# A linear-attention and expert kernel: the engines' order in a loop step laid out anew, weight loads made conditional

## The chip, the cores and the metric

The kernel runs on one core of a Trainium2 chip. The metric is the time of one execution on the device in microseconds. The kernel before was timed three times.

## The reference, cut to what matters

The input is 32 x 256 tokens of 128 numbers. All weights are float32.

```python
xn = layernorm(x)
# gated linear attention, 16 heads of 8; the state S runs over a sequence's 256 tokens
q, k, v = silu(xn @ Wq.T), silu(xn @ Wk.T), silu(xn @ Wv.T)
f = log_sigmoid(xn @ Wf.T);  k = k / max(norm(k), 1e-12)      # per head
S = exp(f) * S + k[:, None] * v[None, :];  o = q @ S          # for each token
o = layernorm(o * sigmoid(xn @ Wg1.T @ Wg2.T)) * ln_w @ Wo.T
# 8 experts, the best 2 of each token, weighted by a softmax
h = xn @ W0[e] + b0[e];  g = silu(xn @ W1[e] + b1[e])
y = (h * g) @ W2[e] + b2[e]
out = x + o + sum(weight * y over the token's two experts)
```

## The kernel before, in words

A first part (up to about 200 us) normalizes the rows, keeps them transposed as a high and a low part for three-product float32 matmuls, routes the tokens, splits the expert weights into `w_dram` and writes keys and norms to DRAM. The change touches it in one place only, where DVE makes `expert_of` (line 1053).

The second part is a loop whose steps u = 0 to 16 do two things at once. One is a unit of 512 tokens of attention: 8 rounds v = 0 to 7 on DVE, each `kv_product`, `scan` and `query_state` on 128x512 tiles, whose results PE sums by `collect_four` into `o_ps`; then `gate_o`, the transposes `turn_outputs` (line 1401), statistics, the product with `wo_c` (`output_product`, line 1407) and ScalarE's `scale_outputs` into `attn`. These last steps belong to the unit before. The other is two blocks (b = 2u and 2u + 1) of 512 rows of one expert each: in chunks c = 0 to 3, which are the same v, PE makes two products `g_ps` and `h_ps` (`up`), ScalarE `gate` (line 772), DVE `hide` (line 1087); in the next block's chunk 1, `down` (lines 1370 and 1372) makes the rows from `hidden`, and ScalarE's `scale_rows` (line 781) writes them to `y_rows`, of which there are two. There are 36 blocks here: 17 steps, and one more pair of blocks behind them in a loop of its own, without attention.

GpSimd (POOL) does nothing in the second part but issue transfers, in an order written out by hand: `gather` (line 603) fetches a block's rows in four indirect DMAs of 128 rows, two blocks ahead; `scatter` (line 615) adds the block's results to `out` in four; `add_attention` (line 623) adds a unit's `attn` to `out`. All that add to `out` must not overlap, so each `scatter` and each `add_attention` first waits until everything issued before it that adds has landed (`y_out`, `attention_added`). Per step the order is: `add_attention`, `gather(b+2)`, `attention_added`, `scatter(b-1)`, `gather(b+3)`, `scatter(b)`. At the end stand `add_attention(15)` and the last scatter.

SP loads each block's weights (`load_up` 1024 KB at line 479, `load_down` 256 KB and two small ones at lines 483 to 485), the unit's values copied to all partitions in 8 loads of 256 KB into `v_wide` (line 506), and keys and norms (lines 498 and 501). `misc_ps` is one PSUM bank that several products take in turn, in an order that `misc_at` numbers.

## Time and profile before

| | us |
|---|---|
| median of 3 runs | 836.51 (834.0 to 840.83) |
| the profiled execution | 831.39 |
| its span, first to last instruction | 829.7 |
| PE busy (matmuls) | 615.3 (74%) |
| DVE busy | 596.6 (72%) |
| POOL busy | 498.0 (60%) |
| ACT busy | 360.2 (43%) |

Transfers move 151.54 MB over the span; TensorE's granted clock is 0.895 of its full 2.4 GHz in the mean. The busy times are shares of the whole span, with the first part in it. For the loop one must take a stretch of it, and add to an engine's busy time what stands between its instructions: an engine that issues transfers is not counted as busy while it goes from one to the next.

### The profile page before, as it was taken

To read this page: it belongs to the slowest core of one execution; us is meant where nothing else is said; L and a number is where in the kernel's file an instruction comes from. 1 tells how busy PE (TensorE), PEld (TensorE's weight loads), DVE (VectorE), ACT (ScalarE), POOL (GpSimd) and SP (SyncE) were. 2 spreads that over 40 slices of the span, in tenths; PEclk is the share of its full clock that TensorE was granted. 3 is DMA by queue.
4 is the path that set the end of the run, shared out by engine and by line. 5 is a ranking of instruction groups with operands and counts; after the bars stand their busy time and mean duration, and the time that the engine had idled before them with its cause. 6 is when DMAs were issued, how large, how long until landed. Compare 5 with 4: busy or idle time off the path is not lost. (4 is left out here: it accounts for less than half of the span.)

```text
span 829.7 us, 13090 instructions
## 1 busy us (share of the span) xinstructions
PE 615.3 (74%) x3363; PEld 457.1 (55%) x3364; DVE 596.6 (72%) x1089; ACT 360.2 (43%) x812; POOL 498.0 (60%) x352
## 2 busy tenths in 40 slices
PE   4345666553799879989888778797988878878950
PEld 3223422222577757767566656576866656656840
DVE  7555489681889978898798885878888879773310
ACT  3232447661325444643445434355354543542520
POOL 2323500003268777677777868778777786787884
PEclk9995669895799979999999998889999999999895
DMA  4267529615798877797787886859788687665543
GB/s 125 91 227 253 186 95 289 218 38 153 228 263 214 210 217 183 189 283 168 190 220 180 240 209 142 234 123 274 162 212 232 158 240 192 136 155 130 128 85 31
DMA packets 102780, 151.54 MB, mean 183 GB/s; under 512 B 16610, under 2 KB 62804, under 8 KB 96852
## 3 DMA queue, kind: packets, MB, share of 16 engines
q1 hardware_dynamic: 64084, 118.45, 45.9%
q0 software_dynamic: 34048, 24.24, 20.2%
q10 hardware_dynamic: 4608, 8.39, 2.7%
q8 instruction: 16, 0.26, 0.1%
q14 instruction: 24, 0.20, 0.1%
HBM read 115.10 MB, written 40.13 MB: 187 GB/s over the span
## 5 line engine op out<-in xcount | busy, mean ns | idle before, releaser
L615 POOL DMA_INDIRECT out_rows<-y_rows,tokens_out x144 | 262.2, 1821 | 59.4 <-issue 40.2
L603 POOL DMA_INDIRECT slot_rows<-xn_dram,tokens_in x152 | 178.8, 1176 | 156.2 <-issue 135.8
L772 ACT ACTIVATE gated<-psum,bias_cur 128x512 f32<-128x512 f32 x144 | 99.2, 689 | 224.4 <-PE psum L1221 223.8
L1372 PE MATMUL psum<-w_cur,hidden 128*128 128x128 f32 x1152 | 157.4, 292 | 0.0
L1116 DVE TENSOR_TENSOR_SCAN state<-decay,kv 128x512 f32<-128x512 f32 x128 | 156.1, 1219 | 0.1
L1087 DVE SCALAR_TENSOR_TENSOR hidden<-psum,bias_cur,gated 128x512 f32<-128x512 f32 x144 | 106.3, 738 | 63.2 <-ACT gated L772 56.2
L1372 PEld LDWEIGHTS psum<-w_cur,hidden 128*128 128x128 f32 x1152 | 148.7, 202 | 0.1
L1219 PE MATMUL psum<-xs_hi,w_cur 128*128 128x512 f32 x288 | 125.4, 436 | 5.6 <-issue 3.5
L1220 PE MATMUL psum<-xs_lo,w_cur 128*128 128x512 f32 x288 | 116.2, 403 | 0.0
L1221 PE MATMUL psum<-xs_hi,w_cur 128*128 128x512 f32 x288 | 116.0, 403 | 0.0
L1107 DVE TENSOR_TENSOR kv<-v_wide,k_cur 128x512 f32<-128x512 f32 x128 | 87.6, 684 | 4.9 <-DVE k_cur L1099 2.4
L1125 DVE TENSOR_TENSOR q_state<-state,q_s 128x512 f32<-128x512 f32 x128 | 87.4, 683 | 0.0
L1219 PEld LDWEIGHTS psum<-xs_hi,w_cur 128*128 128x128 f32 x288 | 55.9, 194 | 48.7 <-issue 35.8
L1370 PE MATMUL psum<-b_cur,pick 128*128 128x128 f32 x144 | 45.9, 319 | 47.1 <-DVE hidden L1087 47.1
L1221 PEld LDWEIGHTS psum<-xs_hi,w_cur 128*128 128x128 f32 x288 | 55.6, 193 | 13.7
L1220 PEld LDWEIGHTS psum<-xs_lo,w_cur 128*128 128x128 f32 x288 | 56.4, 196 | 9.3
L1370 PEld LDWEIGHTS psum<-b_cur,pick 128*128 128x128 f32 x144 | 28.8, 200 | 58.8 <-DVE hidden L1087 31.1
L1219 PE MATMUL psum<-x_hi,proj_hi 128*128 128x512 f32 (+1 forms) x96 | 53.1, 553 | 10.8 <-SPq L514 9.4
L1254 PE MATMUL psum<-ident,xn_all 128*128 128x128 f32 x64 | 17.5, 429 | 51.7 <-DVE xn_all L374 51.7
L1350 PE MATMUL psum<-ident,slot_rows 128*128 128x128 f32 x148 | 26.2, 306 | 36.0 <-DMA slot_rows<-xn_dram,tokens_in 36.0
L561 POOL TENSOR_TENSOR w_cur<-w_raw,w_cur 128x1024 fp32r<-128x1024 f32 x8 | 18.7, 2345 | 53.6 <-ACT w_cur L683 53.6
L623 POOL DMA_DIRECT2D out_rows<-attn x16 | 22.1, 1384 | 44.3 <-DMA out_rows<-y_rows,tokens_out 31.5
(149 smaller groups left out, 883.0 us busy)
## 6 DMA issues: line engine op xcount, KB each, us to landing
w_cur<-w_dram SPq DMA_DIRECT2D x37, 1024.0 KB
v_wide<-v_dram SPq DMA_DIRECT2D x128, 256.0 KB, 5.4
w_cur<-in_w SPq DMA_DIRECT2D x37, 256.0 KB
w_dram<-w_cur SPq DMA_DIRECT2D x8, 1024.0 KB, 4.9
xn_dram<-xn_all SPq DMA_DIRECT2D x16, 272.0 KB, 5.0
x_rows<-in_x SPq DMA_DIRECT2D x16, 256.0 KB, 3.1
w_raw<-in_w SPq DMA_DIRECT2D x16, 256.0 KB, 5.3
k_dram<-k_cur ACTq DMA_DIRECT2D x16, 256.0 KB, 2.3
```

The source lines that it names most:

```text
L603: pool.indirect_dma_start(slot_rows[:, q, s], None, xn_dram, bass.IndirectOffsetOnAxis(tokens_in[:, q, s:s + 1], 0)).then_inc(rows_in[q], 16)
L615: pool.indirect_dma_start(out, bass.IndirectOffsetOnAxis(tokens_out[:, q, s:s + 1], 0), y_rows[:, q, s], None, compute_op=ALU.add).then_in ...
L772: act.activation(gated[:, c % 2], g_ps[c][:, :], ACT.Silu, bias=bias_cur[:, q, HC + c:HC + c + 1]).then_inc(gated_ready, 1)
L1087: dve.scalar_tensor_tensor(out=hidden[:, q, c], in0=h_ps[c][:, :], scalar=bias_cur[:, q, c:c + 1], in1=gated[:, c % 2], op0=add, op1=mul). ...
L1107: dve.tensor_tensor(kv[:, v % 2], v_wide[:, v], k_cur[:, par], mul).then_inc(kv_ready, 1)
L1116: dve.tensor_tensor_scan(state[:, v % 2], decay[:, par], kv[:, v % 2], 0.0, mul, add).then_inc(state_ready, 1)
L1125: dve.tensor_tensor(q_state[:, v], state[:, v % 2], q_s[:, par], mul).then_inc(qs_ready, 1)
L1219: pe.matmul(out_ps, w_h, x_h, start=True, stop=False)
L1220: pe.matmul(out_ps, w_h, x_l, start=False, stop=False)
L1221: return pe.matmul(out_ps, w_l, x_h, start=False, stop=True)
L1370: pe.matmul(rows_ps, pick2[:], b2_cur[:, q], start=True, stop=False)
L1372: ins = pe.matmul(rows_ps, hidden[:, q, c, P * s:P * s + P], w2_cur[:, q, c], start=False, stop=(c == HC - 1))
```

## The change

It moves work between and within the steps:

- POOL's step is now `gather(b+2)`, `scatter(b-2)`, half of `gather(b+3)`, `add_attention(u-2)`, the other half, `attention_added`, `scatter(b-1)`. The scatters come one block later. The last `add_attention` stands before the last loop, and two scatters follow that loop.
- The tail of a unit's outputs goes over two steps: the first `collect_four` at v = 0 of the next step, the second at v = 3, `gate_o` at 4, `turn_outputs` at 6 (into `o_ps` itself), statistics at 7, the square root at v = 0 and the reciprocal at v = 1 of the step after, the product with `wo_c` and `scale_outputs` at v = 3.
- The projection for the gate is made in the unit's own step at v = 4 rather than a step ahead; the others move too.
- On PE `up` comes before `down`, and `down` goes in two halves, in chunks 1 and 2; the bias is added by one product of 512 columns instead of four of 128. The transposes of the gathered rows follow in chunk 2 rather than 1. ScalarE copies them in chunk 3, before its gate, and scales the rows there after it.
- The loads of `w_cur` and `w2_cur` have a condition: they are skipped where the expert is that of two blocks before, whose weights are still in the same buffer. The small ones are always made.

```diff
-MISC_V, MISC_F, MISC_Q, MISC_TURN, MISC_G, MISC_WO = range(MISC)
+MISC = 5
+MISC_V, MISC_WO, MISC_F, MISC_G, MISC_Q = range(MISC)
...
+            def reloaded(b):
+                return sp.value_load(reload[0:1, bass.ds(b, 1)], min_val=0, max_val=1)
...
             def load_up(b, q):
-                e = expert_load(b)
-                sp.dma_start(w_cur[:, q].bitcast(F32), one(w_dram, e)).then_inc(w_in[q], 16)
-                return e
-            def load_down(b, q, e):
-                sp.dma_start(w2_cur[:, q].rearrange("p c d -> p (c d)"), one(w2, e)).then_inc(w2_in[q], 16)
+                e, new = expert_load(b), reloaded(b)
+                sp.dma_start(w_cur[:, q].bitcast(F32), one(w_dram, e), cond=new).then_inc(w_in[q], 16)
+                return e, new
+            def load_down(b, q, loaded):
+                e, new = loaded
+                sp.dma_start(w2_cur[:, q].rearrange("p c d -> p (c d)"), one(w2, e), cond=new).then_inc(w2_in[q], 16)
                 sp.dma_start(b2_cur[0:2, q].bitcast(F32), one(b2_dram, e)).then_inc(w2_in[q], 16)
                 sp.dma_start(bias_cur[:, q], one(biases, e)).then_inc(w2_in[q], 16)
...
-            def gather(b, q):
+            def gather_begin(b, q):
...
-                for s in range(SUBS):
+                gather_subs(q, 0, SUBS // 2)
+            def gather_rest(q):
+                gather_subs(q, SUBS // 2, SUBS)
+            def gather(b, q):
+                gather_begin(b, q)
+                gather_rest(q)
+            def gather_subs(q, first, end):
+                for s in range(first, end):
...
             def step(u, par, k, first, full, more):
                 b = 2 * u
+                gather(b + 2, 0)
+                if not first:
+                    scatter(b - 2, 0)
+                gather_begin(b + 3, 1)
                 if exists(u - 2):
                     add_attention(u - 2, par, b - 1)
-                gather(b + 2, 0)
+                gather_rest(1)
                 if exists(u - 2):
                     attention_added(u - 2)
                 if not first:
                     scatter(b - 1, 1)
-                gather(b + 3, 1)
-                scatter(b, 0)
...
+            add_attention(UNITS - 1, 1, 2 * UNITS)
+            attention_added(UNITS - 1)
             with pool.Fori(UNITS + 1, pairs) as j:
                 gather(2 * j + 2, 0)
+                scatter(2 * j - 2, 0)
+                gather(2 * j + 3, 1)
                 scatter(2 * j - 1, 1)
-                gather(2 * j + 3, 1)
-                scatter(2 * j, 0)
             last = last_pair(pool)
-            add_attention(UNITS - 1, 1, 2 * last + 1)
-            attention_added(UNITS - 1)
+            scatter(2 * last, 0)
             scatter(2 * last + 1, 1)
...
+            def expert_part(b, q, c, u, first):
+                if c == 3:
+                    slot_high_part(b + 1, 1 - q)
+                gate(b, q, c, u)
+                if c == 0:
+                    slot_tokens(b + 2, q)
+                if c == 3:
+                    if not first:
+                        scale_rows(b - 1, 1 - q)
+                    slot_weights(b + 1, 1 - q, u + q)
             def step(u, par, k, first, full, more):
                 for v in range(HD):
...
+                    expert_part(2 * u + v // HC, v // HC, v % HC, u, first and v < HC)
                     if more:
-                        if v == 1:
+                        if v == 0:
                             values(u + 1, 1 - par)
-                        if v == 2:
+                        if v == 4:
                             decays(u + 1, 1 - par)
+                        if v == 7:
+                            queries(u + 1, 1 - par)
+                    if v == 4 and full:
+                        gates(u, par)
+                    if exists(u - 2):
+                        if v == 0:
+                            std_of_o(u - 2)
                         if v == 3:
-                            queries(u + 1, 1 - par)
+                            scale_outputs(u - 2, par)
+                    if not full:
                         if v == 5:
-                            gates(u + 1, 1 - par)
-                    if v == 6 and not first:
-                        std_of_o(u - 1)
...
-            gates(0, 0)
...
-            step_done(dve.tensor_scalar(expert_of[:], expert_f[:], float(E - 1), None, ALU.min))
+            step_done(dve.tensor_scalar(expert_f[:], expert_f[:], float(E - 1), None, ALU.min))
+            step_done(dve.tensor_copy(expert_of[:], expert_f[:]))
+            step_done(dve.memset(reload[:, 0:2], 1))
+            step_done(dve.tensor_tensor(reload[:, 2:SLOT_BLOCKS], expert_f[:, 2:SLOT_BLOCKS],
+                                        expert_f[:, 0:SLOT_BLOCKS - 2], ALU.not_equal))
...
             def block_part(b, q, c, first):
-                if c == 3:
-                    xs_low_part(b + 1, 1 - q)
                 if c > 0:
                     hide(b, q, c - 1)
                 elif not first:
...
+                    if exists(u - 2) and v == 1:
+                        inverse_std_o(u - 2)
                     if not first:
-                        if v == 2:
+                        if v == (4 if full else 2):
                             gate_o(u - 1, 1 - par)
-                        if v == 5:
+                        if v == (7 if full else 4):
                             statistics_o(u - 1)
                             means_o(u - 1)
-                        if v == 7:
-                            inverse_std_o(u - 1)
+                    if not full and v == 6:
+                        inverse_std_o(u - 1)
...
-            def down(b, q, k):
+            def down_begin(b, q, k):
                 pe.wait_ge(hidden_ready, HC * b + HC)
                 wait(pe, y_ready, b)
                 pe.wait_ge(w2_in[q], 48 * k + 48)
-                for s in range(SUBS):
+                pe.matmul(y_ps.rearrange("p (s d) -> p s d", s=SUBS), pick2[:],
+                          b2_cur[:, q].unsqueeze(1).broadcast_to([P, SUBS, D]), start=True, stop=False)
+                down_subs(q, 0, SUBS // 2)
+            def down_rest(q):
+                down_subs(q, SUBS // 2, SUBS).then_inc(down_done, 1)
+            def down_subs(q, first, end):
+                for s in range(first, end):
                     rows_ps = y_ps[:, D * s:D * s + D]
-                    pe.matmul(rows_ps, pick2[:], b2_cur[:, q], start=True, stop=False)
                     for c in range(HC):
                         ins = pe.matmul(rows_ps, hidden[:, q, c, P * s:P * s + P], w2_cur[:, q, c],
-                                        start=False, stop=(c == HC - 1))
-                ins.then_inc(down_done, 1)
+                                        start=False, stop=(s == SUBS - 1 and c == HC - 1))
+                return ins
...
             def turn_outputs(u):
                 pe.wait_ge(o_ready, u + 1)
-                pe.wait_ge(misc_read, misc_at(u, MISC_TURN))
                 for j in range(UT):
-                    ins = pe.transpose(misc_ps[:, D * j:D * j + D], o_s[:, P * j:P * j + P], ident[:])
-                ins.then_inc(misc_done, 1)
+                    ins = pe.transpose(o_ps[:, D * j:D * j + D], o_s[:, P * j:P * j + P], ident[:])
+                ins.then_inc(o_turned, 1)
...
             def block_part(u, q, c, first):
                 b = 2 * u + q
+                up(b, q, c, u)
                 if c == 1 and not first:
-                    down(b - 1, 1 - q, u if q else u - 1)
-                up(b, q, c, u)
-                if c == 1:
+                    down_begin(b - 1, 1 - q, u if q else u - 1)
+                if c == 2:
+                    if not first:
+                        down_rest(1 - q)
                     turn_slots(b + 1, 1 - q, u + q)
             def step(u, par, k, first, full, more):
                 for v in range(HD):
-                    q, c = v // HC, v % HC
-                    block_part(u, q, c, first and q == 0)
-                    if more:
-                        if 1 <= v < 4:
-                            project(u + 1, (V, F, Q)[v - 1], (MISC_V, MISC_F, MISC_Q)[v - 1])
-                        if v == 5:
-                            project(u + 1, G, MISC_G)
...
-                    if not first:
-                        if v == 1:
-                            collect_four(u - 1, 1 - par, 1)
-                        if v == 4:
-                            turn_outputs(u - 1)
-                        if v == 7:
+                    if v == 4 and more:
+                        project(u + 1, F, MISC_F)
+                    block_part(u, v // HC, v % HC, first and v < HC)
+                    if v == 0:
+                        if more:
+                            project(u + 1, V, MISC_V)
...
+                        if not first:
+                            collect_four(u - 1, 1 - par, 0)
+                    if v == (3 if full else 1) and not first:
+                        collect_four(u - 1, 1 - par, 1)
+                    if v == 3:
+                        if exists(u - 2):
+                            output_product(u - 2)
...
+                    if v == 4:
...
+                        if full:
+                            project(u, G, MISC_G)
...
+                    if v == (6 if full else 3) and not first:
+                        turn_outputs(u - 1)
+                    if v == 7:
+                        if more:
+                            project(u + 1, Q, MISC_Q)
...
                             output_product(u - 1)
...
-                    if v == 5 and full:
-                        collect_four(u, par, 0)
...
-            project(0, G, MISC_G)
...
             last = last_pair(pe)
-            down(2 * last + 1, 1, last)
+            down_begin(2 * last + 1, 1, last)
+            down_rest(1)
```

## Rows read from the trace of the kernel before

**Rows 1.** Windows: busy us of PE, PEld, DVE, ACT, POOL; clock, DMA, GB/s.
```profile
280.90:758.10 477.20, 405.99 (x2366) 314.86 (x2364) 389.09 (x652) 221.20 (x522) 361.72 (x238) 0.95 0.77 194
```

**Rows 2.** POOL groups, 280.9 to 758.1 us: busy us, mean ns; idle before.
```profile
L615 POOL DMA_INDIRECT out_rows<-y_rows,tokens_out x112 | 207.5, 1852 | 41.7 <-issue 31.1 <-DMA out_rows<-y_rows,tokens_out 4.1 <-DMA out_rows<-attn 3.7
L603 POOL DMA_INDIRECT slot_rows<-xn_dram,tokens_in x112 | 134.9, 1204 | 34.1 <-issue 33.1 <-DMA out_rows<-attn 0.6 <-DMA out_rows<-y_rows,tokens_out 0.3
L623 POOL DMA_DIRECT2D out_rows<-attn x14 | 19.4, 1384 | 39.8 <-DMA out_rows<-y_rows,tokens_out 29.2 <-issue 10.6
```

**Rows 3.** Timeline of POOL, one step (start, duration, idle before it).
```profile
450.54 1.38 POOL L623 DMA_DIRECT2D out_rows<-attn  x1 [2.71 <-DMA out_rows<-y_rows,tokens_out]
452.23 2.09 POOL L603 DMA_INDIRECT slot_rows<-xn_dram,tokens_in  x1 [0.30 <-issue]
454.62 2.59 POOL L603 DMA_INDIRECT slot_rows<-xn_dram,tokens_in  x1 [0.30 <-issue]
457.51 0.95 POOL L603 DMA_INDIRECT slot_rows<-xn_dram,tokens_in  x1 [0.30 <-issue]
...
486.40 1.39 POOL L623 DMA_DIRECT2D out_rows<-attn  x1 [3.19 <-DMA out_rows<-y_rows,tokens_out]
```

**Rows 4.** Waits from 280.9 to 758.1 us (total, times, longest).
```profile
PEld psum L1350 <- DMA slot_rows<-xn_dram,tokens_in: 35.5, 13, 5.9
```

**Rows 5.** Timeline of PE: the first product of `down` in two blocks.
```profile
256.97 0.33 PE L1370 MATMUL psum<-b_cur,pick 128*128 128x128 f32 x1 [0.61 <-DVE hidden L1087]
...
272.06 0.33 PE L1370 MATMUL psum<-b_cur,pick 128*128 128x128 f32 x1 [1.99 <-DVE hidden L1087]
```

**Rows 6.** The page's part 5: the bias product.
```profile
L1370 PE MATMUL psum<-b_cur,pick 128*128 128x128 f32 x144 | 45.9, 319 | 47.1 <-DVE hidden L1087 47.1
```

**Rows 7.** The page's part 6: the large weight load.
```profile
w_cur<-w_dram SPq DMA_DIRECT2D x37, 1024.0 KB
```

**Rows 8.** Landing of the attn store: all; at 692.39; at 556.59 and 812.48.
```profile
DMA to landing us min/median/max: 4.4/6.3/8.9
...
DMA to landing us min/median/max: 8.1/8.1/8.1
...
DMA to landing us min/median/max: 4.4/4.4/4.4
```

**Rows 9.** Timelines of POOL and SP around these stores.
```profile
556.59 1.38 POOL L623 DMA_DIRECT2D out_rows<-attn  x1 [3.39 <-DMA out_rows<-y_rows,tokens_out]
...
557.96 2.94 SPq L506 DMA_DIRECT2D v_wide<-v_dram  x4
...
691.12 2.94 SPq L506 DMA_DIRECT2D v_wide<-v_dram  x4
...
692.39 1.38 POOL L623 DMA_DIRECT2D out_rows<-attn  x1 [2.64 <-DMA out_rows<-y_rows,tokens_out]
...
701.37 1.63 POOL L615 DMA_INDIRECT out_rows<-y_rows,tokens_out  x1 [2.13 <-DMA out_rows<-attn]
```

**Rows 10.** Timeline of POOL at the end.
```profile
808.60 1.55 POOL L615 DMA_INDIRECT out_rows<-y_rows,tokens_out  x1 [0.30 <-issue]
812.48 1.38 POOL L623 DMA_DIRECT2D out_rows<-attn  x1 [2.32 <-DMA out_rows<-y_rows,tokens_out]
817.74 1.65 POOL L615 DMA_INDIRECT out_rows<-y_rows,tokens_out  x1 [3.88 <-DMA out_rows<-attn]
```

**Rows 11.** Timeline of ScalarE ahead of the first block.
```profile
209.75 0.60 ACT L815 ACTIVATE gate_t<-psum 128x512 f32<-128x512 f32 x1 [1.74 <-PE psum L1221]
```

**Rows 12.** Timeline of DVE beside the gathers of group 3.
```profile
452.21 1.22 DVE L1116 TENSOR_TENSOR_SCAN state<-decay,kv 128x512 f32<-128x512 f32 x1
...
455.19 1.22 DVE L1116 TENSOR_TENSOR_SCAN state<-decay,kv 128x512 f32<-128x512 f32 x1
```

**Rows 13.** POOL's busy time in two steps.
```profile
382.48:415.66 33.18, 24.24 (x17) 0.95 0.78 201
450.53:486.39 35.86, 27.80 (x17) 1.00 0.78 210
```

76 lines of the change are left out of this document (30 added, 46 removed).

## The prediction, made before the changed kernel was run

> **What bounds the kernel now.** I read the windows view first. In the steady stretch from 280.9 to 758.1 us, fourteen steps of 34.09 us each (477.2 / 14), no engine is full by its busy time: PE 406.0, DVE 389.1, POOL 361.7 of 477.2 us [rows 1]. That table hides what POOL does between its instructions. The groups of POOL's instructions show it: in those fourteen steps 112 scatters, 112 gathers and 14 accumulating stores of attn, 207.5 + 134.9 + 19.4 = 361.8 us busy, and 41.7 + 34.1 + 39.8 = 115.6 us idle ahead of them [rows 2]. Together that is 477.4 us: there is nothing else. Most of the idle time is the 0.30 us that stands ahead of every instruction in the timeline [rows 3], 238 x 0.30 = 71.4 us. What is left is 44.2 us of waits, 3.16 us per step, and by their releasers nearly all of it is for POOL's own transfers: 39.8 - 14 x 0.30 = 35.6 us ahead of the accumulating store, for the scatter just issued, and up to 4.1 + 3.7 = 7.8 us ahead of scatters, for scatters and stores; what other engines could have caused is 3 us at most in all [rows 2]. So a step is POOL's: 25.84 us busy + 17 x 0.30 = 5.10 + 3.16 of waits = 34.10.
>
> The other side of it stands with PE: its transposes of the gathered rows wait 35.5 us in 13 stretches for the gather's transfer [rows 4]. PE waits for POOL, not POOL for PE. And the two `down` products at 256.97 and 272.06 us [rows 5], before POOL has fallen behind, are 15.1 us apart: half a step, so the compute engines alone would walk at about 30.2 us a step. They have about 3.9 us of slack per step.
>
> **The change, part by part.** *PE.* The bias product goes from four 128-column products per block to one of 512 columns. The four cost 4 x 0.319 = 1.28 us [rows 6]; even if the wide one were free that is 2.6 us per step, and it lies behind POOL. The halves of `down`, the outputs' transposes in `o_ps` instead of `misc_ps`, the product with `wo_c` a step later and DVE's new order are all in the same place. I cost them at nothing; the cover is the 3.9 us of slack, and if they cost more than that, POOL's cover is gone and each further microsecond is paid 15 times.
>
> *DVE's routing.* Three more small operations (copy, memset, not_equal) once, beside PE's table products that DVE waits for next: nothing, at most 1 us.
>
> *SP.* One load of 1024 KB and one of 256 KB per block become conditional; the larger is issued 37 times [rows 7]. A block whose expert is that of two blocks before needs none. With 8 experts in order, each change of expert costs at most two loads: 2 + 7 x 2 = 16 of 37 are left, 21 x 1.31 = 27 MB less of 151.5 MB. No wait for `w_cur` or `w2_cur` is seen on PE, so the loads themselves are hidden; what they may give is a quieter HBM for the transfers that POOL waits for.
>
> *POOL.* This is where the time is decided. Per step it issues the same 8 gathers, 8 scatters and 1 accumulating store; only their order is new. Before: store, 4 gathers, (store landed), 4 scatters, 4 gathers, 4 scatters, and the store waits at once for these. After: 4 gathers, 4 scatters, 2 gathers, store, 2 gathers, (store landed), 4 scatters.
> (a) The wait ahead of the store: the last scatter ends and the store starts 39.8 / 14 = 2.84 us later [rows 2]. Now two gathers lie between: 2 x (1.204 + 0.30) = 3.01 us. So 2.54 us of waits fall to about 0.2 (kept for the late ones; 3.19 us idle was seen [rows 3]).
> (b) The wait behind the store: it was covered by four gathers, 1.38 + 0.30 + 6.02 = 7.7 us, now by two, 1.38 + 0.30 + 3.01 = 4.69 us. The store lands 4.4 to 8.9 us after issue, median 6.3 [rows 8]; and where it was late, landing at 692.39 + 8.1 = 700.49, the scatter started at 701.37, 0.88 later [rows 8, 9]. So the new wait is landing + 0.88 - 4.69: with 6.3 it is 2.5 us, with 4.4 it is 0.6, with 8.1 it is 4.3.
> Which landing? The same store landed in 4.4 us when the four 256 KB loads of `v_wide` were issued 1.4 us behind it, and in 8.1 us when they were issued 1.3 us ahead [rows 8, 9]. After the change the store stands some 17 us into POOL's step (four gathers 6.0, four scatters 4 x 2.15 = 8.6, two gathers 3.0), nearly on the second group of `v_wide` loads by my reading of the semaphores, so nothing excludes either end. I take 6.1 us, the median less a little for the missing weight loads: a wait of 2.3 us.
> (c) The rest, 3.16 - 2.54 = 0.62, of which 3.7 / 14 = 0.26 was (b) before; 0.4 stays.
> New waits per step 0.2 + 2.3 + 0.4 = 2.9, against 3.16: 0.26 less, over 15 steps -3.9 us.
> (d) The end. Before, POOL's last items are four scatters, store, four scatters, with waits of 2.3 and 3.9 us [rows 10]. After, both waits of the last store come earlier but stay, and the scatters of the last two blocks follow the block before with nothing between: two new waits of about 2.3 - 0.3 = 2.0 us: +4.0.
> (e) The start. ScalarE's `gate_t` at 209.75 us, with 1.74 us of waiting ahead of it, drops out ahead of the first block [rows 11], up to 2.3 us earlier; but POOL has one order more in which it can run out of work while compute sets the pace (it gets its first scatter a block later). I take 0, between -2 and +3.
> (f) POOL's busy time beside DVE. A gather took 2.09 us at 452.23 beside a scan that began at 452.21, and 2.59 us at 454.62 beside one that ended at 456.41, where an undisturbed one takes 0.95 [rows 3, 12]. DVE does the same operations as before, so I leave the sum at 25.84 us; its bounds are two steps as they were, 24.24 and 27.80 us busy [rows 13].
> The Trainium skill ("SBUF — State Buffer", "SBUF: two separate sides") has it that VectorE and GpSimd share one SBUF port pair as an exclusive lock, held for a whole instruction, which a VectorE operation with two SBUF inputs takes too; by that rule the time goes with how the two engines fall beside each other, which is the case of (f), and the trace agrees.
>
> The sum: -3.9 + 4.0 + 0 = +0.1 us on the profiled execution's 831.4 us (span 829.7 and 1.7 around it). That execution lies 5.1 us under the median of the three timed runs, 836.5, against which the change is timed: **836 us**.
>
> **The rivals.** *Quiet landings (faster).* If the weight loads were what made the store late, it lands in about 5.0 us: the wait (b) is 1.2, the step's waits 0.1 + 1.2 + 0.3 = 1.6, and 15 x (1.6 - 3.16) + 4 = -19 us: 817. At the quietest, 4.4 us, it is 15 x (1.0 - 3.16) + 4 - 2 = -30: 806. For it: 4.4 us at 812.5 us, when no load is left [rows 8, 10]. Against it: the landing of 8.1 us fell beside `v_wide` loads, which stay.
> The Trainium skill ("DMA: Bandwidth & Descriptors", "Anatomy of one DMA — SWDGE (gpsimd) path") gives a DMA of GpSimd about 2.0 us and its bytes at 436 GB/s; for 256 KB that would be an estimated 2.6 us and no wait (b) at all; the trace's 4.4 us at the quietest speaks against it.
>
> *The store lands among the `v_wide` loads (slower).* One mechanism, place (b): with 8.1 us the wait is 4.3, the step's 4.9, and 15 x (4.9 - 3.16) + 4 = +30: 867; with 7.3 us it is 3.5 and 4.1, +18: 855. It decides, that is costs over 8 us in all, from a landing of about 6.7 us (15 x 0.34 = 5 and the 4 of (d)). For it: store and loads meet, as worked out above, and the two gathers ahead of the store are in its queue. Against it: 1.25 MB less in more than half of the blocks.
>
> *POOL beside DVE otherwise.* With every step like the lighter one of [rows 13], 14 x (24.24 - 25.84) = -22 us, 814; like the heavier, 14 x (27.80 - 25.84) = +27, 864. Only a new fixed phase of the two engines would do this.
>
> *Compute becomes the pace.* `scale_rows` of a block needs the scatter of two blocks before it landed, and that scatter now comes one block later in POOL's order. So ScalarE will wait there, in place of PE at the gathered rows. While the walk of 30.2 us plus what the new order adds stays under 34.1 that costs nothing; at 35 us it costs 15 x 0.9 = 14, and 4: 854.
>
> *The loads are skipped and nothing follows.* That is in the forecast already.
>
> **How the numbers follow.** My forecast, about no change, 0.37. Quiet landings 0.28 and the light side of POOL beside DVE 0.07: faster. The late store 0.17, the heavy side 0.06, compute 0.05: slower. The forecast's own range, with a landing from 5.5 to 6.7 us, is 15 x 0.6 = 9 us to either side, 828 to 845. The whole range leaves out the quietest landing and the late one of 8.1 us, a tenth on each side: 813 to 857. Measurements of this kernel can tell about 1% from no change: faster by over 1% 0.35, within 1% 0.37, slower by over 1% 0.28.
>
> **What would show it.** POOL's groups in the same stretch: the idle time ahead of the store falls from 2.84 to under 0.6 us each, that ahead of the scatters rises by 2 to 2.5 us per step, released by the transfer out_rows<-attn; the sum of POOL's waits is near 3 us per step and its busy time near 25.8. PE's wait for the gathered rows goes down, and ScalarE waits ahead of y_rows for out_rows. SP's queue moves some 27 MB less. At the end two waits of 2.3 us stand ahead of the last two groups of scatters. I am wrong if POOL shows long waits for ScalarE or PE (then compute is the pace), if the store lands below 5 us or above 7 us in most steps, or if POOL's busy time per step leaves 25 to 26.7 us.

## The result and the profile after

| | before | after |
|---|---|---|
| median of 20 runs each, us | 832.99 (823.14 to 846.34) | 842.13 (833.89 to 853.65) |
| ratio, 95% interval | | 1.0156 (1.0125 to 1.0188) |
| profiled execution, us | 831.39 | 846.85 |
| its span, us | 829.7 | 845.0 |

The forecast was 836, no change. The change costs 9.1 us by the medians, 15.3 us by the two profiled executions; that of the changed kernel lies 4.7 us above its median. The ratios here and below leave out, for each kernel, the slow executions, those more than 1.5% above its fastest, and so are not quite the quotients of the medians. Timed once more later, the same pair gave 1.0047 (0.9986 to 1.0108), an interval that holds no change, so the size of the loss differs from timing to timing, and one profile of each kernel is not enough. Three of the changed kernel and two of the kernel before are used below.

The page's part 1 of the changed kernel, which answers to the table before (busy us, share, instructions):

```profile
PE 602.0 (71%) x3256; PEld 447.3 (53%) x3256; DVE 593.2 (70%) x1092; ACT 371.2 (44%) x812; POOL 514.6 (61%) x352
```

PE has 13 us less, DVE 3 less, and POOL, with the same 312 transfers, 16.6 us more (498.0 before). GpSimd's groups over fourteen steps of the changed kernel, 294.0 to 773.3 us, which answer to [rows 2] (a 113th gather at the edge is in them):

```profile
L630 POOL DMA_INDIRECT out_rows<-y_rows,tokens_out x112 | 213.3, 1904 | 70.1 <-DMA out_rows<-attn 39.9 <-issue 27.4 <-ACT tokens_in L808 1.5
L618 POOL DMA_INDIRECT slot_rows<-xn_dram,tokens_in x113 | 139.1, 1231 | 34.4 <-issue 33.8 <-DMA out_rows<-y_rows,tokens_out 0.3 <-ACT weight_cur L781 0.3
L638 POOL DMA_DIRECT2D out_rows<-attn x14 | 20.4, 1460 | 3.4 <-DMA out_rows<-y_rows,tokens_out 2.1 <-issue 1.3
```

The idle time moved as forecast: ahead of the stores 39.8 -> 3.4 us, ahead of the scatters 41.7 -> 70.1, of which 39.9 is for the landing of the attn store. What was not forecast stands left of the bar: a scatter takes 1904 ns in place of 1852, a gather 1231 in place of 1204.

Two sums of GpSimd's timeline are used from here on. **Stretch**: its busy time less about what the same instructions take with nothing beside them (gather 0.968, scatter 1.583, store 1.38 us, so 21.79 us a step). **Waits**: the time between its instructions less 0.30 us each; of fourteen steps they are those from the wait ahead of the first store up to, and without, the one ahead of the fifteenth. A transfer's **landing** is the time from its issue to its arrival. From the first gather to the end of the last scatter (312 instructions):

| us | before | after |
|---|---|---|
| busy | 462.9 | 479.6 |
| of it stretch | 65.7 | 82.4 |
| 311 gaps of 0.30 | 93.3 | 93.3 |
| waits: start, 14 steps, end | 23.4 + 44.3 + 7.7 = 75.4 | 24.4 + 36.2 + 13.7 = 74.2 |
| sum | 631.6 | 647.1 |

The waits are what they were (-1.2). All of this pair's loss, +16.7 of +15.5, is stretch. By all five profiles (below) the waits fell by 14.5 us and the stretch grew by 17.3.

TensorE was granted a lower clock in the changed kernel's fourteen steps, 0.92 of full speed in place of 0.95 (columns as in [rows 1]; the clock stands behind POOL's busy time):

```profile
294.01:773.32 479.31, 389.61 (x2240) 301.72 (x2239) 372.60 (x640) 228.50 (x513) 371.79 (x239) 0.92 0.66 144
```

It is not the loss itself, as GpSimd's idle time for other engines is under 2 us in the groups above; no run shows whether it had a part in where the engines' work falls.

Where the stretch arises shows in the windows of two steps in a row, the later one first:

```profile
507.74:542.89 35.15, 22.34 (x109) 15.79 (x110) 20.25 (x29) 13.99 (x32) 24.26 (x17) 0.76 0.69 171
470.16:507.74 37.58, 33.50 (x203) 26.57 (x201) 33.97 (x64) 18.84 (x43) 30.95 (x18) 1.00 0.60 129
```

In the later step DVE is busy for 20 of 35 us, in the one before it for 34 of 37.6: the compute engines catch up in one and stall in the next. In the busy step POOL takes 30.95 us for what takes it 24.26 in the other. Such a burst in POOL's timeline:

```profile
414.38 3.23 POOL L618 DMA_INDIRECT slot_rows<-xn_dram,tokens_in  x1 [0.30 <-issue]
...
421.47 3.34 POOL L630 DMA_INDIRECT out_rows<-y_rows,tokens_out  x1 [0.30 <-issue]
```

and in DVE's:

```profile
414.40 0.69 DVE L1142 TENSOR_TENSOR q_state<-state,q_s 128x512 f32<-128x512 f32 x1
415.00 0.69 DVE L1124 TENSOR_TENSOR kv<-v_wide,k_cur 128x512 f32<-128x512 f32 x1
415.60 1.22 DVE L1133 TENSOR_TENSOR_SCAN state<-decay,kv 128x512 f32<-128x512 f32 x1
...
420.95 0.69 DVE L1142 TENSOR_TENSOR q_state<-state,q_s 128x512 f32<-128x512 f32 x1
421.55 0.69 DVE L1124 TENSOR_TENSOR kv<-v_wide,k_cur 128x512 f32<-128x512 f32 x1
422.15 1.23 DVE L1133 TENSOR_TENSOR_SCAN state<-decay,kv 128x512 f32<-128x512 f32 x1
```

Three DVE operations with both inputs in SBUF follow each other without a gap, and a gather of 0.97 us takes 3.23, a scatter of 1.58 takes 3.34. The Trainium skill ("SBUF — State Buffer", "Who interferes with whom") says that a DVE instruction with two SBUF inputs contends with a GpSimd instruction that reads SBUF, and that issue order decides which of two contending instructions blocks; the longer durations agree with the first. They do not show the second: the gather began at 414.38 and the DVE operation at 414.40, and it is the gather that is longer while DVE's 0.69 us is what it takes elsewhere.

The stall itself, in the waits from 280 to 760 us (total, times, longest):

```profile
PEld psum L1239 <- ACT attn L847: 65.9, 13, 11.1
ACT y_rows L799 <- DMA out_rows<-y_rows,tokens_out: 63.8, 13, 10.2
```

Neither was there before. ScalarE cannot refill `y_rows` until the scatters have read it, which now come a block later; `scale_outputs` stands behind that in ScalarE's queue, and PE's projection F waits for `misc_ps`, which `scale_outputs` reads. PE's wait for gathered rows [rows 4] is down from 35.5 to 1.4 us.

POOL's timeline where the store landed late, and at the end (answers to [rows 9] and [rows 10]):

```profile
507.75 1.43 POOL L638 DMA_DIRECT2D out_rows<-attn  x1 [0.52 <-issue]
...
518.65 1.63 POOL L630 DMA_INDIRECT out_rows<-y_rows,tokens_out  x1 [6.00 <-DMA out_rows<-attn]
...
823.84 1.56 POOL L630 DMA_INDIRECT out_rows<-y_rows,tokens_out  x1 [2.63 <-DMA out_rows<-y_rows,tokens_out]
...
833.59 1.56 POOL L630 DMA_INDIRECT out_rows<-y_rows,tokens_out  x1 [2.59 <-DMA out_rows<-y_rows,tokens_out]
```

The page's part 3, SP's queue:

```profile
q1 hardware_dynamic: 58036, 90.92, 35.7%
```

It moved 118.45 MB before: 27.5 MB less, 21 x 1.31. Of the 37 large weight loads 21 are skipped.

### The profile page after: what moved, and what is told of

Read it like the earlier page. It is cut to its first block and busy times, and to the rows that moved or that the text cites. A ratio compares the mean times of both kernels' runs of the same rounds, so it can differ in the third digit from the quotient of the medians.

```text
span 845.0 us, 13035 instructions
## 1 busy us (share of the span) xinstructions
PE 602.0 (71%) x3256; PEld 447.3 (53%) x3256; DVE 593.2 (70%) x1092; ACT 371.2 (44%) x812; POOL 514.6 (61%) x352
## 5 line engine op out<-in xcount | busy, mean ns | idle before, releaser
L630 POOL DMA_INDIRECT out_rows<-y_rows,tokens_out x144 | 267.6, 1858 | 86.8 <-DMA out_rows<-attn 42.6
L618 POOL DMA_INDIRECT slot_rows<-xn_dram,tokens_in x152 | 188.8, 1242 | 166.3 <-issue 140.6
L1400 PEld LDWEIGHTS psum<-w_cur,hidden 128*128 128x128 f32 x1152 | 142.2, 195 | 6.1
L1400 PE MATMUL psum<-w_cur,hidden 128*128 128x128 f32 x1152 | 142.4, 278 | 0.0
L1239 PE MATMUL psum<-xs_hi,w_cur 128*128 128x512 f32 x288 | 128.5, 446 | 16.8 <-ACT gated L790 6.6
L1239 PE MATMUL psum<-x_hi,proj_hi 128*128 128x512 f32 (+1 forms) x96 | 55.2, 575 | 92.9 <-ACT attn L847 63.4
L1241 PE MATMUL psum<-xs_hi,w_cur 128*128 128x512 f32 x288 | 117.9, 410 | 0.0
L1239 PEld LDWEIGHTS psum<-x_hi,proj_hi 128*128 128x128 f32 x96 | 22.3, 232 | 117.5 <-ACT attn L847 65.9
L1239 PEld LDWEIGHTS psum<-xs_hi,w_cur 128*128 128x128 f32 x288 | 57.6, 200 | 45.6 <-issue 18.3
L799 ACT ACTIVATE y_rows<-psum,weight_cur 128x128 f32<-128x128 f32 x144 | 41.0, 370 | 91.2 <-DMA out_rows<-y_rows,tokens_out 91.2
L1241 PEld LDWEIGHTS psum<-xs_hi,w_cur 128*128 128x128 f32 x288 | 57.3, 199 | 14.5
L773 ACT ACTIVATE xs_hi<-psum 128x512 fp32r<-128x512 f32 x37 | 22.2, 600 | 86.7 <-PE psum L1370 86.7
L1096 DVE TENSOR_TENSOR xs_lo<-psum,xs_hi 128x512 fp32r<-128x512 f32 x37 | 25.5, 688 | 34.6 <-ACT xs_hi L773 34.5
```

The source lines that it names most:

```text
L618: pool.indirect_dma_start(slot_rows[:, q, s], None, xn_dram, bass.IndirectOffsetOnAxis(tokens_in[:, q, s:s + 1], 0)).then_inc(rows_in[q], 16)
L630: pool.indirect_dma_start(out, bass.IndirectOffsetOnAxis(tokens_out[:, q, s:s + 1], 0), y_rows[:, q, s], None, compute_op=ALU.add).then_in ...
L799: act.activation(y_rows[:, q, s], y_ps[:, D * s:D * s + D], ACT.Copy, scale=weight_cur[:, q, s:s + 1])
L1239: pe.matmul(out_ps, w_h, x_h, start=True, stop=False)
L1241: return pe.matmul(out_ps, w_l, x_h, start=False, stop=True)
L1400: ins = pe.matmul(rows_ps, hidden[:, q, c, P * s:P * s + P], w2_cur[:, q, c], start=False, stop=(s == SUBS - 1 and c == HC - 1))
```

## The experiments

Each ratio is against the kernel before on the same chip. Stretch and waits are sums over the 14 steps between attn stores, from one profile each, and a profile is of one execution: a_pool_old's lies 11.2 us above the median of its kernel, those of a_vthin, a_242_y4 and b_242 by some 8 us, those of a_load_all, a_242 and a_242_tail by 5 to 6. The unaltered kernels themselves differ from execution to execution by up to 9.7 us in the stretch and 17.4 in the waits, so smaller differences are not read as effects.

| run | ratio | step | stretch | waits |
|---|---|---|---|---|
| before | | 34.09 | 56.5 | 44.3 |
| before_again | | 33.65 | 46.8 | 48.1 |
| after | 1.0156 | 34.24 | 66.7 | 36.2 |
| after_timed | 1.0047 | 33.15 | 65.0 | 22.7 |
| after_again | one run | 32.48 | 59.6 | 18.8 |
| b_thin | 0.9340 | 30.39 | 2.2 | 47.5 |
| a_thin | 0.9360 | 29.74 | 3.9 | 37.5 |
| b_skip | 0.9934 | 33.54 | 49.5 | 44.7 |
| a_load_all | 1.0089 | 33.89 | 77.7 | 19.6 |
| a_y4 | 1.0279 | 34.51 | 52.6 | 52.4 |
| a_pool_old | 1.0205 | 35.26 | 52.4 | 67.2 |
| b_pool_new | 1.0432 | 35.30 | 43.5 | 75.7 |
| a_vthin | 0.9986 | 33.59 | 78.7 | 13.8 |
| a_vthin_y4 | 1.0000 | 33.05 | 55.8 | 29.0 |
| b_242 | 1.0025 | 33.82 | 54.4 | 43.2 |
| b_pool_242 | 1.0131 | 34.00 | 60.6 | 38.2 |
| a_242 | 0.9769 | 31.76 | 61.5 | 6.7 |
| a_242_y4 | 0.9782 | 32.25 | 57.1 | 17.9 |
| a_242_tail | 0.9676 | 31.68 | 65.4 | 1.3 |
| a_242_tail_all | 0.9799 | 32.16 | 65.0 | 8.8 |

**Is it DVE that stretches GpSimd's instructions?** The same edit in both kernels:

```diff
-dve.tensor_tensor(kv[:, v % 2], v_wide[:, v], k_cur[:, par], mul)
+dve.tensor_tensor(kv[:, v % 2, 0:16], v_wide[:, v, 0:16], k_cur[:, par, 0:16], mul)
```

and so for the scan and the product with `q_s`. Both kernels thus leave out 496 of each unit's 512 tokens of the attention; `q_state` is set to zero once, so PE's work stays.

> The kernel before with kv_product, scan and query_state on 16 of 512 columns, so part of the attention is left out; the transfers and POOL's order are whole. Theory A (POOL's transfer instructions are held up by DVE's operations with two SBUF inputs): POOL's gathers and scatters fall from 1.20 and 1.85 us to about 0.97 and 1.58, a step from 34.1 to about 30 us, the kernel by some 55 to 70 us. Theory B (they are held up by the transfers in flight): they stay at 1.20 and 1.85, and the time falls by under 10 us.

> The changed kernel with the same three operations on 16 of 512 columns, part of the attention left out. Theory A (what the change lost is more overlap of POOL with a DVE that works in bursts): POOL's busy time per step is again near 21.8 us, as in the same experiment on the kernel before, and the difference of the two kernels shrinks from 13 us to the 4 us of the two waits at the end and 0 to 3 at the start: 4 to 7 us. Theory B (the difference is in the waits for the attn store or in the order): it stays at 10 to 15 us.

Measured: 777.68 us, 0.9340 (0.9285 to 0.9395), and 779.68 us, 0.9360 (0.9299 to 0.9421). GpSimd's groups in fourteen steps of b_thin:

```profile
L617 POOL DMA_INDIRECT out_rows<-y_rows,tokens_out x112 | 177.7, 1587 | 42.4 <-issue 31.2 <-DMA out_rows<-y_rows,tokens_out 9.6 <-DMA out_rows<-attn 1.0
L605 POOL DMA_INDIRECT slot_rows<-xn_dram,tokens_in x112 | 110.3, 985 | 34.1 <-issue 31.6 <-ACT tokens_out L786 1.5 <-DMA out_rows<-attn 0.6
```

A scatter is at 1587 ns, a gather at 985: with the three operations short, the stretch is gone (56.5 -> 2.2 and 66.7 -> 3.9 us), and 9 us between the kernels have become 2, less even than the 4 to 7 of theory A. It is these DVE operations that hold GpSimd up. Both kernels are some 6.5% faster without them, but the shorter DVE work is in that figure too (54.8 us for the kernel before, just under the 55 to 70 expected).

**The skipped loads.** In the changed kernel the condition is made always true; in the kernel before the condition alone is added.

```diff
-                    expert_f[:, 0:SLOT_BLOCKS - 2], ALU.not_equal)
+                    expert_f[:, 2:SLOT_BLOCKS], ALU.is_equal)
```

```diff
-sp.dma_start(w_cur[:, q].bitcast(F32), one(w_dram, e)).then_inc(w_in[q], 16)
+sp.dma_start(w_cur[:, q].bitcast(F32), one(w_dram, e), cond=new).then_inc(w_in[q], 16)
```

> The changed kernel with the condition always true: every block loads its weights. If the skipped loads gave anything, the attn store lands later (over 6.4 us in the mean) and this is 3 to 10 us slower than the changed kernel; if skipping is what made the change slower, it is faster than the changed kernel, near the kernel before.

> The kernel before with the conditional weight loads alone. If POOL's waits for landings depend on the weight loads: 2 to 8 us faster than before (waits per step from 3.16 to about 2.8). If loads are hidden and landings don't depend on them: same within 0.3%. If the condition costs: slower.

Measured: 1.0089 (1.0023 to 1.0156) with all loads made, against 1.0156 and 1.0047 with them skipped, so skipping brings the changed kernel nothing that shows, and is not clearly what makes it slower either; the store lands in 4.7 / 5.2 / 7.4 us (least, median, most) with all loads made, so its landing is not later either. The kernel before gains 0.7% by skipping, 0.9934 (0.9890 to 0.9978).

**Order of the compute engines against order of GpSimd.** Each is combined with the other's old half. a_pool_old is the changed kernel with GpSimd's step and end of before; b_pool_new is the kernel before with GpSimd's step and end of after, no load skipped. For a_pool_old:

```diff
-gather(b + 2, 0)
-scatter(b - 2, 0)
-gather_begin(b + 3, 1)
 add_attention(u - 2, par, b - 1)
-gather_rest(1)
+gather(b + 2, 0)
 attention_added(u - 2)
 scatter(b - 1, 1)
+gather(b + 3, 1)
+scatter(b, 0)
```

and the other way round for b_pool_new.

> The changed kernel (compute order, weight loads and all) with GpSimd's order of the kernel before, in the steps and at the end: store, four gathers, scatters, four gathers, scatters. Theory A: scatters come a block earlier again, so ScalarE no longer waits for y_rows and the stretch beside VectorE returns to about 4.0 us a step; the wait ahead of the store returns (2.5 us or more, as scale_outputs now sits later in the step), the wait behind it is under 0.5: step 33.8 to 34.3, ratio 0.997 to 1.010. Theory B (the compute order alone causes the stretch): the stretch stays at 4.6 to 5.0 us, and with 2.5 to 3 us of waits the ratio is 1.013 to 1.025. The first scatters come at about 240 us instead of 248 by both, and the two waits of 2.6 us at the end go.

> The kernel before with GpSimd's order of the change alone (steps and end); compute order and weight loads are those of before. It completes the square: new compute order with GpSimd's old one gave 1.0205, both new 1.0156. Theory A (the loss sits in GpSimd's order: a scatter group a block later, the landing of the store uncovered, two more waits at the end, three us at the start): first scatter at about 248 us, waits a step 2.6 to 3.2, mostly behind the store, ratio 1.005 to 1.020. Theory D (each half is bad with the other's old half only, as the new compute order finishes attn later in the step and the new GpSimd order wants it later): here attn is early, so the wait ahead of the store is 0 in every step, and the rest as in theory A. A ratio over 1.02 would say that the new compute order makes up for something of GpSimd's.

Measured: 1.0205 (1.0131 to 1.0279) and 1.0432 (1.0368 to 1.0497); with both new, 1.0156 and 1.0047. GpSimd's order alone is clearly worse than both halves together; the compute order alone is worse than their second timing, while its interval meets that of the first. In a_pool_old the wait ahead of the store is 4.5 us a step, partly for the scatters just issued and partly for `attn`, which comes later in the new compute order; the stretch is 52.4, or 3.7 a step, near its theory A, while the ratio is in the range of theory B, so neither holds as a whole. In b_pool_new, its scatters, and ScalarE's wait at `y_rows`:

```profile
L625 POOL DMA_INDIRECT out_rows<-y_rows,tokens_out x112 | 200.6, 1791 | 97.9 <-DMA out_rows<-attn 68.1 <-issue 28.3 <-ACT tokens_in L803 0.9
...
ACT y_rows L794 <- DMA out_rows<-y_rows,tokens_out: 53.4, 16, 5.8
```

68.1 us of idle time are for the store, landing (by the rows of its store) in 5.1 / 8.0 / 11.9 us; the waits are 5.4 us a step, where 2.6 to 3.2 were expected. So GpSimd's order alone is worth a clear loss, and the new compute order wins most of it back; that it does so in part by where SP's loads then fall beside the store is likely from the later landings here, but not tested. The ratio beyond 1.02 was named in the expectation as that case. The stretch here, 43.5 us, is the least of all runs with the whole attention, although ScalarE stalls at `y_rows` for 53.4 us: that stall by itself does not make the stretch.

**Does the stall at `y_rows` make the stretch?** Four buffers in place of two (`tokens_out` likewise, and the number of pairs of blocks, 18, is a constant):

```diff
-y_rows = sb("y_rows", [P, 2, SUBS, D], to=late)
+y_rows = sb("y_rows", [P, 4, SUBS, D], to=late)
-wait(act, y_out, 64 * (b - 1))
+wait(act, y_out, 64 * (b - 3))
```

> The changed kernel with four buffers of y_rows and tokens_out in place of two, so that ScalarE's scale_rows waits for the scatters of three blocks before, not of one (the number of pairs, 18 with these inputs, is a constant in this kernel). Theory A (the changed order makes ScalarE wait for the scatters to hand y_rows back; behind that stall the compute engines catch up in bursts in which VectorE's kv products and scans follow each other closely, and a burst stretches GpSimd's instructions): the wait of ScalarE ahead of y_rows (91.2 us in the sum of the changed kernel) goes to under 15 us, GpSimd's stretch beside VectorE goes from 4.8 us a step back to about 4.0, the step from 34.2 to about 33.5, and the time lands 8 to 12 us under the changed kernel, at 1.000 to 1.006 of the kernel before. Theory B (the bursts come from the new order of PE's and VectorE's work itself, not from y_rows): the wait goes, the stretch stays at 4.6 to 5.0 us a step, and the ratio stays at 1.013 to 1.019.

Measured: 846.93 us, 1.0279 (1.0220 to 1.0338). The waits of the other engines in it:

```profile
PEld psum L1370 <- DMA slot_rows<-xn_dram,tokens_in: 58.3, 15, 9.7
PEld psum L1239 <- ACT attn L848: 19.5, 13, 1.5
```

The wait at `y_rows` is gone, and the stretch fell to 52.6 us as theory A had it; the time went up all the same, against both theories. The stall is not gone but moved, to the gathered rows (58.3 us, where PE had 1.4 without this edit), and GpSimd's waits rose from 36.2 to 52.4.

**What makes the store land late?** From the second unit on the loads of `v_wide` bring 16 of 512 columns; DVE multiplies what the first unit left in the others, so the work is whole and the values are not.

```diff
-sp.dma_start(v_wide[:, v], rows...)
+sp.dma_start(v_wide[:, v, 0:16], rows[:, 0:16]...)
```

a_vthin_y4 has the four buffers of `y_rows` too.

> The changed kernel, but the loads of v_wide bring 16 of 512 columns from the second unit on (the values that VectorE multiplies are then in part those of the first unit; its work is as long as before). Theory A (the store lands late in every second step because the four 256 KB loads of v_wide lie in the DMA queues ahead of it): no landing over 5.5 us, mean 4.4 to 5.0 in place of 6.35; the wait behind the store falls from 2.55 to 0.6 to 1.2 us, the step from 34.2 by 1.0 to 2.0 us unless the stretch beside VectorE grows, ratio to the kernel before 0.985 to 1.000. Theory B (the store is late because GpSimd's own queue holds gathers and scatters ahead of it): landings stay at 6 us and over in every second step, ratio 1.012 to 1.019.

> The changed kernel with the thin loads of v_wide (16 of 512 columns from the second unit on: landing of the store 5.1 us, waits of GpSimd 13.8 us in 14 steps, but stretch beside VectorE 78.7 us) and four buffers of y_rows besides. Theory A (ScalarE's stall at y_rows bunches VectorE's work, and that stretches GpSimd's instructions): the stretch falls to 55 to 65 us in the 14 steps, the waits stay under 25, the ratio goes from 0.9986 to 0.970 to 0.985. Theory E (a seesaw: GpSimd's stretch grows by what its waits lose, y_rows has nothing to do with it): stretch 75 to 82 us, ratio 0.994 to 1.003. If the stretch falls and waits for gathered rows or landings take its place as before, 0.985 to 0.997 and neither alone explains it.

Measured: 0.9986 (0.9947 to 1.0025) and 1.0000 (0.9950 to 1.0050). In a_vthin the store lands in 4.6 / 5.0 / 5.9 us, and the waits fall from 36.2 to 13.8 us as theory A had it; the stretch rises from 66.7 to 78.7. Taking the stall at `y_rows` away besides brings the stretch to 55.8, inside theory A's figures, and the waits to 29.0, outside them: the time does not move, which is theory E's ratio without its stretch. And there the store lands late again, without `v_wide`. Two stores of a_vthin_y4 in POOL's timeline:

```profile
426.95 1.47 POOL L641 DMA_DIRECT2D out_rows<-attn  x1
...
462.88 1.47 POOL L641 DMA_DIRECT2D out_rows<-attn  x1
```

the large weight load beside each in SP's:

```profile
427.82 0.34 SPq L485 DMA_DIRECT2D w_cur<-w_dram  x1
...
463.91 0.10 SPq L485 DMA_DIRECT2D w_cur<-w_dram  x1
```

and the landing of the two stores, in the same order:

```profile
DMA to landing us min/median/max: 10.0/10.0/10.0
...
DMA to landing us min/median/max: 5.2/5.2/5.2
```

At 463.91 the 1024 KB weight load is skipped (0.10 us in SP's queue) and the store lands in 5.2 us; at 427.82 it is made (0.34 us), 0.9 us behind the store, and the store takes 10.0. In that profile the five stores with a made load between 1.2 us ahead and 0.9 behind took 9.0, 10.0, 9.9, 6.7 and 8.6 us, the seven with a skipped one within 2 us 4.9 to 6.0. A megabyte from SP close to the store delays it: here it is weights. That it is `v_wide` in the changed kernel is likely but less well shown: with its loads thin the latest of fourteen landings is 5.9 us, with them whole it is 10.0, 9.4 and 6.9 in the three profiles. The Trainium skill ("DMA: Bandwidth & Descriptors", "Queues, rings and completion order") says that each SDMA engine takes turns, packet by packet, between the queues it has work for; a store of 256 KB that lands later beside a megabyte agrees with it.

**Covering the landing.** The order "242": two gathers, scatters of block b-2, two gathers, store, four gathers, scatters of block b-1.

```diff
+gather_begin(b + 2, 0)
-gather(b + 2, 0)
 scatter(b - 2, 0)
-gather_begin(b + 3, 1)
+gather_rest(0)
 add_attention(u - 2, par, b - 1)
-gather_rest(1)
+gather(b + 3, 1)
 attention_added(u - 2)
 scatter(b - 1, 1)
```

a_242_y4 has the four buffers of `y_rows` besides; b_pool_242 has this order and the changed kernel's end in the kernel before, with no load skipped; b_242 has its own order of the kernel before with the store moved, and the last store ahead of the last loop:

```diff
-add_attention(u - 2, par, b - 1)
-gather(b + 2, 0)
+gather_begin(b + 2, 0)
+add_attention(u - 2, par, b - 1)
+gather_rest(0)
+gather_begin(b + 3, 1)
 attention_added(u - 2)
 scatter(b - 1, 1)
-gather(b + 3, 1)
+gather_rest(1)
 scatter(b, 0)
```

> The changed kernel with GpSimd's step in the order two gathers, scatters of block b-2, two gathers, store, four gathers, scatters of block b-1: four gathers lie behind the store in place of two, to cover its landing. Waits a step fall from 2.6 us to 0.5 to 1.0 us by both theories, as 4 x 1.54 us of gathers cover all but the longest of the landings (6.35 us mean, up to 10). Theory A (GpSimd's issue sets the pace, and what it gains in waits partly comes back as stretch, since the store now depends on attn a little earlier or the bursts stay): step 32.6 to 33.4, 12 to 25 us less than the changed kernel, ratio 0.985 to 1.001. Theory C (the compute chain with its stall at y_rows sets the pace, and GpSimd's waits are slack): ratio unchanged at 1.012 to 1.019, the waits only move ahead of the scatters or gathers.

> The kernel before with only the store moved: two gathers, store, two gathers, two gathers of the next block, then the wait for the landing and scatters of block b-1, two gathers, scatters of block b; at the end the last store comes ahead of the last loop. The compute engines' order is that of before. If the wait ahead of the store (2.54 us a step) is all there is to win in the order and goes behind two gathers (2 x 1.5 us), and four gathers behind the store cover the landing (4.4 to 6 us): waits fall from 3.16 to 0.8 to 1.3 us a step, 15 x 2.1 = 30 us less, ratio 0.960 to 0.970. If part comes back as stretch beside VectorE (theory A, GpSimd's instructions meet the same scans in a shorter step: 4.0 to 5.0 us a step), ratio 0.970 to 0.985. If the compute chain then becomes the pace (it walked at 30 us with VectorE thin) no further gain than that, and idle shows ahead of the scatters for y_rows.

> The kernel before with GpSimd's order alone of the run that gave 0.977 (two gathers, scatters of block b-2, two gathers, store, four gathers, scatters of block b-1). If the four gathers behind the store are what matters and the compute order and the skipped loads bring little, the waits are under 0.8 us a step, stretch 4.0 to 4.5, step 31.5 to 32.2, ratio 0.973 to 0.990. If the order of the compute engines is needed for it (PE's wait for gathered rows, up to 10 us in the kernel before, then holds up the scatters), waits of 2 us and more stand ahead of gathers or scatters and the ratio is 0.995 to 1.01.

> GpSimd's order of the run with two gathers, scatters, two gathers, store, four gathers, scatters (ratio 0.977, stretch beside VectorE 4.39 us a step, waits 0.5), and four buffers of y_rows besides, which took the stretch from 4.76 to 3.75 us in the order of the change. If the stretch follows the stall at y_rows, it falls to 3.7 to 4.0 us here, waits stay under 0.8, the step goes from 31.76 to 31.1 to 31.4: 5 to 9 us less, ratio 0.966 to 0.972. If freeing y_rows only moves compute's stall to the gathered rows, as it did in the order of the change (PE's wait for them 55 us there), the ratio stays within 0.973 to 0.985.

Measured: a_242 0.9769 (0.9715 to 0.9822), waits 36.2 -> 6.7 us, stretch 61.5, more gained than even theory A had: GpSimd's waits were not slack, and the landing was the largest of them. Its groups:

```profile
L630 POOL DMA_INDIRECT out_rows<-y_rows,tokens_out x112 | 211.0, 1884 | 40.4 <-issue 31.6 <-DMA out_rows<-attn 3.8 <-DMA out_rows<-y_rows,tokens_out 3.2
L638 POOL DMA_DIRECT2D out_rows<-attn x14 | 20.4, 1458 | 3.7 <-DMA out_rows<-y_rows,tokens_out 3.0 <-issue 0.6
```

Only 3.8 us of the 39.9 for the landing are left, and 3.7 ahead of the stores. The kernel before takes nothing from its own version, b_242: 1.0025 (0.9973 to 1.0077); the two waits at the store fell from 39 us to 11, and others rose by 26, of them 18 ahead of the scatters of block b, now issued behind fewer gathers, and 9 ahead of the next block's gathers, for ScalarE's `tokens_in`; its ratio lies above all that was expected. Nor from this one, b_pool_242: 1.0131 (1.0065 to 1.0196), against 0.9799 for the new compute order with all loads made (a_242_tail_all, whose end is better by some 1%). In it PE waits 34 us for gathered rows, and 5.6 us of GpSimd's waits are for ScalarE's `tokens_in`. The new compute order is worth 2 to 4% under either order with later scatters, and costs 2% under GpSimd's old one. Four buffers of `y_rows` brought nothing here either: 0.9782 (0.9723 to 0.9841), as the second case of its expectation said.

**The end.** The last loop's gathers go between the last store and the wait for it, and two of them between two groups of scatters.

```diff
 add_attention(UNITS - 1, 1, 2 * UNITS)
-attention_added(UNITS - 1)
 with pool.Fori(UNITS + 1, pairs) as j:
     gather(2 * j + 2, 0)
+    attention_added(UNITS - 1)
     scatter(2 * j - 2, 0)
-    gather(2 * j + 3, 1)
+    gather_begin(2 * j + 3, 1)
     scatter(2 * j - 1, 1)
+    gather_rest(1)
```

> The order that gave 0.977 with another end: the gathers of the last loop come between the last store and the wait for its landing (4.87 us of waiting there), and two gathers come between the last loop's two groups of scatters. If GpSimd's queue sets the end, 5 to 7 us less: ratio 0.968 to 0.972. If the compute engines do, whose last blocks the scatters wait for, ratio 0.975 to 0.980 and the waits only move.

> The best version so far (two gathers, scatters, two gathers, store, four gathers, scatters; new end; ratio 0.9676), with every weight load made as in the kernel before. Skipping gave the kernel before 0.7% and the changed kernel nothing. If the gain here is GpSimd's order with the landing covered, the ratio stays within 0.964 to 0.976; if the covered landing needs the quiet queue of the skipped loads, landings grow past 8 us, the wait behind the store comes back with 1 us and more a step, and the ratio is 0.980 or more.

Measured: 802.62 us, **0.9676** (0.9630 to 0.9722), the fastest of all kernels here; the waits at the end went from 11.8 to 5.7 us. With all weight loads made 0.9799 (0.9758 to 0.9840), between the two cases of its expectation and at the edge of the second, whose wait of 1 us a step did not come back (waits 8.8 us in fourteen steps): skipping is worth 1.2% here, where it was worth nothing in the changed kernel, and why is not shown.

**One kernel, several executions.** Both kernels unaltered.

> The changed kernel once more, for a second profile. In the first one GpSimd was busy for 479.6 us from its first gather on, 82.4 of it stretch, with 74.2 us of waits. If the larger stretch belongs to the kernel it lies over 75 us again; if it belonged to that execution, which was 4.7 us over the median, it lies near the 65.7 us of the kernel before.

> The kernel before once more, for a second profile: stretch 60 to 71 us and waits 70 to 80 us if the first one (65.7 and 75.4) was typical.

> The changed kernel, unaltered, timed again in rounds with the kernel before. If the loss of the first timing (1.0156, 1.0125 to 1.0188) belongs to the kernel, the ratio is 1.010 to 1.020 and 821.7 us was the lower end of a wide spread. If it does not hold from one timing to the next, the ratio is 0.990 to 1.005, the forecast of no change was as good as the measurement, and the stretch in the profile is near 70 us as in the second profile, not 82.

after_again took 821.69 us, 12 us less than the fastest of the twenty before it; its stretch from the first gather on is 70.7 us, between its two cases, and its waits 61.4. before_again: 827.67 us, 55.2 and 82.6, so both of its expected ranges were missed. after_timed: 835.77 us, 1.0047 (0.9986 to 1.0108), the ratio of its second case with the stretch of its first, 80.2 us, and waits of 57.9. The means over the profiles are 60.5 us of stretch and 79.0 of waits before, 77.8 and 64.5 after: the change takes 14.5 us of waits away and brings 17.3 us of stretch. The larger stretch is there in all three profiles of the changed kernel (over 70 us, where the kernel before has 65.7 and 55.2); the waits are not as steady. The idle time for the store's landing in fourteen steps was 39.9 us in the first profile and 24.8 and 28.8 in the later two. The landings, worked out as the start of the scatter behind the store less its issue and less the 0.88 us of [rows 8, 9], were 6.35 us in the mean, against 5.32 and 5.77.

## Why the prediction was wrong

The measured 842.13 us lies inside the forecast's 828 to 845, but that range was worked out from the store's landing alone, and what fills it is something else.

- *GpSimd's issue bounds the loop.* Held, in so far as waits taken from it came off the time: a_242 has 29.5 us less of them in its fourteen steps, and its span is 35.3 us shorter.
- *(a) The wait ahead of the store, 2.54 -> 0.2.* Right: none is left. *(c) 0.4 left of the others:* 0.1.
- *(b) a wait behind the store of 2.3 us.* Right in its mechanism: 2.55, then 1.5 and 1.8 in the later profiles. The landing of 6.1 us was 6.35, 5.3 and 5.8, so part of the closeness is that execution's. All three together: 2.9 us forecast for a step, 2.58 measured.
- *(d) +4.0 at the end.* The two new waits are there, 2.63 and 2.59 us where 2.3 were forecast. The end has 6.0 us more (7.7 -> 13.7), the rest of it about the last stores.
- *(e) 0 at the start.* Its waits grew by 1.0. The first scatter comes at 248.40 us in place of 239.85, and the start's stretch grew by 6.5, on six instructions more: a second, smaller miss of the same kind as (f).
- *(f) "DVE does the same operations as before, so I leave the sum at 25.84 us".* **This is the step that failed.** It does the same operations, but where they fall beside GpSimd's changed: 26.55 us a step, +10.2 us in fourteen steps, and +6.5 in the start, together +16.7. The larger stretch was there in the later profiles of the changed kernel too, and a_thin shows whose it is: with DVE's three operations short it is gone. The band in which the forecast would have counted this right (25 to 26.7) was too wide: 0.7 us a step, inside the band, is two thirds of the loss, and the start has the rest.
- *The compute order at nothing, behind 3.9 us of slack.* Wrong as a separate term: with GpSimd's new order alone the ratio is 1.043, so the compute order is worth 3 to 4% there, by landing and waits. With GpSimd's old order it costs 2%.
- *The loads.* 27.5 MB less, as forecast, with no gain in the changed kernel; the gain in the kernel before (0.7%) was not forecast.

Of the rivals, *POOL beside DVE otherwise*, held at 0.06 for its slow side, named the mechanism: a third of its price came, 0.71 of 1.96 us a step. *Compute becomes the pace* foretold ScalarE's stall ahead of `y_rows`. That stall often goes with the stretch: with it the eight profiles of the new compute order under a later scatter have 59.6 to 78.7 us. With it taken away, in three pairs, the stretch went 66.7 (65.0, 59.6) -> 52.6, 78.7 -> 55.8 and 61.5 -> 57.1, the last within what executions of one kernel differ by. But in each pair GpSimd's waits rose as well, by 16.2, 15.2 and 11.2 us, and in none did the time fall; a_242 and a_242_tail have a stall of only 12 and 11 us with a stretch of 61.5 and 65.4, and b_pool_new has the stall and the least stretch. So the runs do not separate the stall from another reading, that an engine which waits less meets DVE's operations more: stretch and waits trade places. What is shown is that the extra stretch comes from DVE's three operations. Why they fall worse in the new order, and why the alternation of idle and dense steps is strong in one execution and weak in another (stretch 82.4 and 70.7, same kernel), stays open.

## What to carry to other kernels

Where the engine that sets the pace is slowed by another one's work, its busy time is no constant of the kernel: moving either engine's work changes it, and a sum that keeps it fixed should carry its full spread in the forecast's range. Count what stands between a transfer and the wait for its landing, against its slowest landing and not the median: two more gathers behind the store were worth about 3% here. Try an order of one engine together with the orders of the engines that feed it: GpSimd's new order alone cost 4%, and with the new compute order at most 1.6%.

## Not expected of the hardware

The scan, kv product and q_state product on DVE make GpSimd's transfer instructions longer, by some 54 us in fourteen steps of the kernel before (56.5 -> 2.2 with them short); one scatter of 1.58 us took 3.34. In a_vthin_y4 a 256 KB accumulating store landed in 4.9 to 6.0 us with the weight load beside it skipped, and in up to 10.0 us with a 1024 KB load issued 0.9 us behind it. A skipped conditional transfer takes 0.08 to 0.10 us of SP's queue, a made one 0.34. Twenty executions of the changed kernel lay between 834 and 854 us, and a later one took 822.
